# Macaron block on one core: the attention's c rows turned on TensorE instead of VectorE, with new engine orders over pairs of units

**Trace summary.** One profiled execution on the slowest core, in us unless ns is written; L12 is line 12 of the kernel. 1 busy time (PEld: TensorE's weight loads), 2 busy tenths in 40 slices (PEclk: granted clock), 3 DMA queues, 4 the chain that ended last, 5 costly groups with the idle time before them and its releaser, 6 DMA issues.

```text
span 737.7 us, 12810 instructions
## 1 busy us (share of the span) xinstructions
PE 644.2 (87%) x2920; PEld 416.8 (57%) x2920; DVE 632.6 (86%) x1767; ACT 481.0 (65%) x872; POOL 228.2 (31%) x254
## 2 busy tenths in 40 slices
PE   1799936998998998999999999989989988996997
PEld 0599824655555555555555555555555543446996
DVE  7677767999999999999999999999999994376776
ACT  2333415887888888878878888878888875123332
POOL 6100003344444435443444443434444341000000
PEclk9999958899999999999999999999999999998999
DMA  7000016545556545565554655445565440000000
GB/s 225 14 1 2 0 32 139 144 128 121 140 132 162 131 100 149 120 160 121 131 133 116 157 131 146 128 115 140 132 162 130 102 115 0 1 0 1 16 14 28
DMA packets 60308, 72.29 MB, mean 98 GB/s; under 512 B 7680, under 2 KB 31488, under 8 KB 60288
## 3 DMA queue, kind: packets, MB, share of 16 engines
q1 hardware_dynamic: 57632, 70.81, 38.2%
q10 hardware_dynamic: 2656, 1.25, 0.7%
HBM read 4.40 MB, written 1.05 MB: 7 GB/s over the span
## 4 chain that ended last, share of the span: by engine, by line
DVE 57%; PE 24%; issue 14%; ACT 2%; DVEq 1%; DMA 1%; SPq 0%; ACTq 0%
DVE bmax L744 20%; DVE oT L794 8%; DVE bsum L736 6%; PE psB L904 6%; DVE st L778 5%; PE psY L904 3%; DVE st L779 3%; PE psA L1106 3%; PE psA L869 2%; PE psA L871 2%; PE psA L870 2%; DVE st L753 2%; DVE ctile L784 2%; DVE st L783 2%; DVE nm L748 1%
## 5 line engine op out<-in xcount | busy, mean ns | idle before, releaser
L345 POOL TENSOR_TENSOR half<-e_sb 128x512 f32<-128x512 f32 x128 | 163.6, 1278 | 206.7 <-ACT e_sb L444 200.2
L444 ACT ACTIVATE e_sb<-psA,nm 128x512 f32<-128x512 f32 x256 | 162.1, 685 | 8.6 <-DVE nm L748 5.0
L744 DVE TENSOR_REDUCE bmax<-psA 128x16 f32<-128x1024 f32 x128 | 154.3, 1205 | 3.6 <-PE psA L982 2.6
L455 ACT ACTIVATE pT<-psB 128x512 f32<-128x512 f32 x256 | 139.0, 597 | 3.7 <-PE psB L1000 3.7
L1000 PE MATMUL psB<-q_lc,k_hb 81*128 81x512 f32 x256 | 91.5, 439 | 37.0 <-ACT q_lc L500 36.8
L961 PE MATMUL psY<-pT,v_st 128*64 128x512 f32 x512 | 123.8, 605 | 0.0
L991 PE MATMUL psB<-q_hh,k_hl 128*128 128x512 f32 x256 | 95.3, 412 | 1.7 <-ACT pT L455 1.7
L1000 PEld LDWEIGHTS psB<-q_lc,k_hb 81*128 81x128 f32 x256 | 41.4, 191 | 91.3 <-ACT q_lc L500 64.5
L415 ACT ACTIVATE e_sb<-psA 128x512 f32<-128x512 f32 x72 | 42.6, 598 | 74.5 <-PE psA L871 72.1
L500 ACT ACTIVATE q_lc<-oT 17x512 fp32r<-17x512 f32 x64 | 40.0, 626 | 76.9 <-DVE oT L794 76.8
L977 PE MATMUL psA<-k_hl,q_hh 128*128 128x512 f32 x256 | 81.7, 400 | 4.9 <-DMA k_hl<-qk_pair 2.2
(11 more groups left out here) (130 smaller groups left out, 971.7 us busy)
## 6 DMA issues: line engine op xcount, KB each, us to landing
q_hh<-qk_pair SPq DMA_DIRECT2D x128, 128.0 KB, 2.3
k_hl<-qk_pair SPq DMA_DIRECT2D x128, 128.0 KB, 2.3
q_lc<-qk_pair SPq DMA_DIRECT2D x64, 128.0 KB, 2.3
k_hb<-qk_pair SPq DMA_DIRECT2D x64, 128.0 KB, 2.3
v_st<-v_next SPq DMA_DIRECT2D x32, 256.0 KB, 2.6
xs_hi<-xT_hi SPq DMA_DIRECT2D x15, 256.0 KB, 2.3
xs_lo<-xT_lo SPq DMA_DIRECT2D x15, 256.0 KB, 2.4
x<-in_L_attn_x SPq DMA_DIRECT2D x4, 256.0 KB, 3.9
```

Source lines behind the costliest of these rows:

```text
L345: pool.tensor_tensor(hv, ev[:, :, 0:BLK // 2], ev[:, :, BLK // 2:BLK], ALU.add)\
L444: ins = nc.scalar.activation(e_sb[:, g, (q % 2) * S:(q % 2 + 1) * S], psA[:, q, :], ACT.Exp, bias=nm[:, k % 2, q:q + 1])
L455: nc.scalar.activation(pTs[u_k][:, k, :], psB[k % 2][:, :], ACT.Exp)\
L744: step(V.tensor_reduce(bmax_n[:, g * 2 * NBLK:(g + 1) * 2 * NBLK], psA[:, 2 * g:2 * g + 2, :].rearrange("p t (j k) -> p (t j) k", k=BLK), ...
```

**Old kernel.**

- median of 3 runs: 740.54 us (740.34 to 740.72)
- profiled execution: 739.53 us, span 737.7 us
- TensorE busy (weight loads apart): 644.2 us, 87%
- VectorE busy: 632.6 us, 86%
- ScalarE busy: 481.0 us, 65%
- GpSimd busy: 228.2 us, 31%
- chain that ended last, by engine: VectorE 57%, TensorE 24%, issue 14%, ScalarE 2%

**Computes.**

```python
def step(carry, kv):                       # over 8 blocks of 64 keys
    o, m, l = carry
    s = jnp.einsum('bhnqd,bhkd->bhnqk', qb, kj) * scale
    m_new = jnp.maximum(m, s.max(axis=-1))
    p = jnp.exp(s - m_new[..., None])
    alpha = jnp.exp(m - m_new)
    l_new = alpha * l + p.sum(axis=-1)
    o_new = (alpha[..., None] * o + jnp.einsum('bhnqk,bhkd->bhnqd', p, vj)) / l_new[..., None]
    return ((o_new, m_new, l_new), None)
```

**Change tried.** The four VectorE transposes per unit go. `ctile` becomes as wide as `q_lc` is tall (81), with c in the same columns as its rows there, and TensorE turns it in four transposes of 128 queries each into bank 2 of psA, the first bank of the scores' second half. ScalarE copies rows 64 to 80 of that bank into `q_lc`. The second half of a later unit's scores now waits for that copy, and the transposes wait until the exponentials of the next unit's scores have been read. The orders of the three engines over a pair of units are laid out anew.

```diff
--- before.py
+++ after.py
@@ -76,8 +76,6 @@
         w_raw = oT[:, 0:NH * F]
         router_raw = oT[:, 2048:2048 + P]
         block_raw = oT[HD:CR, 8192:8192 + S]
-        ctT = [oT[HD + n * SUB:HD + (n + 1) * SUB, (B * PAIRS - 1) * S:B * PAIRS * S]
-               for n in range(2)]
         xs_hi = sb("xs_hi", [D, S], fp32r)
         xs_lo = sb("xs_lo", [D, S], fp32r)
         w_hi = sb("w_hi", [D, 2, P], fp32r)
@@ -113,7 +111,7 @@
         nm = sb("nm", [P, 2, QT])
         tiny = sb("tiny", [P, 1])
         st = sb("st", [P, 5, QT * NBLK])
-        ctile = sb("ctile", [P, QT, SUB])
+        ctile = sb("ctile", [P, QT, CR])
 
 
         psA = ctx.enter_context(nc.psum_tensor("psA", [P, 4, S], fp32))
@@ -148,7 +146,7 @@
 
         s_ps = sem("s_ps"); nm_s = sem("nm_s"); e_s = sem("e_s"); half_s = sem("half_s")
         bsum_s = sem("bsum_s"); ln_in = sem("ln_in"); ln_s = sem("ln_s")
-        c_s = sem("c_s"); cT_s = sem("cT_s")
+        c_s = sem("c_s"); cT_ps = sem("cT_ps"); cT_s = sem("cT_s")
         sT_ps = sem("sT_ps"); pT_s = sem("pT_s"); o_ps = sem("o_ps"); o_s = sem("o_s")
         zT_ps = sem("zT_ps"); zT_s = sem("zT_s"); z_ps = sem("z_ps"); z_s = sem("z_s")
         out_s = sem("out_s")
@@ -495,30 +493,29 @@
                 def c_rows(k):
                     m = unit(i, s + k)
                     if is_unit(m):
-                        act.wait_ge(c_s, m + 1)
+                        act.wait_ge(cT_ps, m + 1)
                         past(act, sT_ps, QT * (m - NU + 1))
-                        nc.scalar.activation(q_lc[(s + k) % NU][HD:CR, :], ctT[k % 2][0:CR - HD, :],
-                                             ACT.Copy)\
-                            .then_inc(cT_s, 1)
+                        nc.scalar.activation(q_lc[(s + k) % NU][HD:CR, :], psA[HD:CR, QT // 2, :],
+                                             ACT.Copy).then_inc(cT_s, 1)
 
                 weighted(0, 0)
+                logs(1)
                 weighted(0, 1)
+                q_hi()
                 exps(2, 0)
-                logs(1)
-                q_hi()
                 exps(2, 1)
-                last_output()
                 weighted(0, 2)
+                k_hi()
                 weighted(0, 3)
                 c_rows(1)
-                k_hi()
                 weighted(1, 0)
                 weighted(1, 1)
+                last_output()
                 exps(3, 0)
                 logs(2)
+                exps(3, 1)
                 weighted(1, 2)
                 weighted(1, 3)
-                exps(3, 1)
                 c_rows(2)
                 v_part()
 
@@ -778,21 +775,12 @@
                     step(V.tensor_tensor(lsum, lsum, dd, ALU.subtract))
                     step(V.tensor_tensor_scan(back[:, ::-1], reset1[:, ::-1], lsum[:, ::-1], 0.0,
                                               ALU.mult, ALU.add))
-                    V.tensor_tensor(ctile[:, :, 1:1 + NBLK].bitcast(fp32r), each(nm_m), tiles(back),
+                    past(dve, cT_ps, m)
+                    V.tensor_tensor(ctile[:, :, C0:C0 + NBLK].bitcast(fp32r), each(nm_m), tiles(back),
                                     ALU.subtract)
                     step(V.tensor_tensor(tiles(c), each(nm_m), tiles(back), ALU.subtract))
-                    step(V.tensor_tensor(ctile[:, :, 1 + NBLK:1 + 2 * NBLK].bitcast(fp32r), tiles(c),
-                                         ctile[:, :, 1:1 + NBLK], ALU.subtract))
-
-                def rows(k):
-
-                    m = unit(i, s + k)
-                    if is_unit(m):
-                        past(dve, cT_s, m - 1)
-                        to = ctT[k % 2].rearrange("r (t a i) -> r a t i", t=QT, i=SUB)
-                        for a in range(P // SUB):
-                            ins = V.transpose(to[:, a], ctile[a * SUB:(a + 1) * SUB, :, :])
-                        ins.then_inc(c_s, 1)
+                    V.tensor_tensor(ctile[:, :, C0 + NBLK:CR], tiles(c), ctile[:, :, C0:C0 + NBLK],
+                                    ALU.subtract).then_inc(c_s, 1)
 
                 def q_lo():
                     if is_pair(p):
@@ -807,28 +795,26 @@
                         V.tensor_tensor(qk_pair[:, 3, :].bitcast(fp32r), psM[:, :], qk_pair[:, 2, :],
                                         ALU.subtract).then_inc(k_lo_s, 1)
 
+                prefix_maxima(1)
                 sums(1, 0)
-                prefix_maxima(1)
+                differences(1)
+                sums(1, 1)
+                running_sums(1)
                 maxima(2, 0)
-                sums(1, 1)
-                differences(1)
-                running_sums(1)
                 maxima(2, 1)
+                q_lo()
                 weights(1)
-                q_lo()
+                sums(2, 0)
                 prefix_maxima(2)
-                rows(1)
+                k_lo()
+                sums(2, 1)
                 maxima(3, 0)
-                k_lo()
-                sums(2, 0)
-                sums(2, 1)
-                differences(2)
                 running_sums(2)
                 maxima(3, 1)
+                differences(2)
                 weights(2)
-                rows(2)
-
-            TURN_MARKS = NU * 8
+
+            TURN_MARKS = NU * 7
             for i in (-1, 0):
                 for s in range(0, NU, 2):
                     pair_of_units(i, s)
@@ -973,6 +959,8 @@
                     if g == 0:
                         pe.wait_ge((qk0_s, qk1_s)[k % 2], 16 * QK_DMAS * (pair(i, s + k) + 1))
                     past(pe, e_s, 2 * n + g - 1)
+                    if g == 1:
+                        past(pe, cT_s, n - 1)
                     for q in (2 * g, 2 * g + 1):
                         T.matmul(psA[:, q, :], q_hh[tn][:, q * P:(q + 1) * P], k_hl[tn][:, :],
                                  start=True, stop=False)
@@ -1014,6 +1002,17 @@
                         for k in range(QT // 2, QT):
                             pe.wait_ge(pT_s, QT * unit(i, s - 1) + k + 1)
                             product((s // 2 + 1) % 2, k)
+
+                def turn_c(k):
+                    m = unit(i, s + k)
+                    if is_unit(m):
+                        pe.wait_ge(c_s, m + 1)
+                        if is_unit(unit(i, s + k + 1)):
+                            pe.wait_ge(e_s, 2 * m + 4)
+                        for q in range(QT):
+                            ins = T.transpose(psA[0:CR, QT // 2, q * P:(q + 1) * P], ctile[:, q, :],
+                                              ident[:, :])
+                        ins.then_inc(cT_ps, 1)
 
                 p = pair(i, s + 4)
 
@@ -1055,27 +1054,29 @@
                 scores(2, 0)
                 scoresT(0, 1)
                 add_c(0, 0)
+                scores(2, 1)
                 add_c(0, 1)
-                scores(2, 1)
                 project_q()
                 scoresT(0, 2)
+                last_products()
                 scoresT(0, 3)
-                last_products()
                 add_c(0, 2)
+                project_k()
                 add_c(0, 3)
+                turn_c(1)
+                scoresT(1, 0)
                 scores(3, 0)
-                project_k()
-                scoresT(1, 0)
                 scoresT(1, 1)
                 add_c(1, 0)
                 add_c(1, 1)
                 scores(3, 1)
                 scoresT(1, 2)
+                scoresT(1, 3)
                 project_v()
-                scoresT(1, 3)
                 add_c(1, 2)
                 add_c(1, 3)
                 first_products()
+                turn_c(2)
 
             def turn_others():
```

**Forecast.** VectorE was taken to bound the attention at 15.7 us a pair, then TensorE at 15.0 to 15.4; 0.5 us saved a pair, 16 us in all, gave 725 us, with 8 chances in 10 for 714 to 739.

**After the run.** The edit cost 6.1% of the run time.

The changed kernel takes 786.33 us (786.12 to 787.51, 4 runs) against 740.63 us for the kernel before in the same series: a ratio of 1.061, 95% interval 1.057 to 1.065. It is 46 us slower, where 725 us had been forecast.

The account below looks back on a forecast made before the run.

Parts of the forecast that it names:

- The bound moves from VectorE to TensorE, and only the difference is won: Attention: VectorE's 15.7 us a pair gives way to TensorE's 15.0 to 15.4, saving 0.3 to 0.7 us a pair.
- The price of the turn on TensorE: TensorE, attention: four transposes between products cost 0.45 to 0.5 us, so 0.9 to 1.0 us a pair.
- It leaves VectorE 12.5 us a pair: VectorE, attention: two times 1.26 us of transposes go from every pair, leaving 12.5 us of its 15.0.
- Walking through the new orders with these durations, each transpose finds its c tile finished: TensorE's transposes: c tile finished and exponentials read about half a microsecond before TensorE comes; the rows' copy (0.63 us) hides.
- little slack at the end of the pair: End of a pair, where ScalarE's last exponentials, VectorE's weights and TensorE's transposes meet: orders seem to close, with little slack.
- The strongest way to the other side: TensorE stops before each transpose for exponentials or c, 0.5 us or more; pair 16.0 us, kernel 750; chance of slower 0.12.

**Why the prediction was wrong.**

**The main cause.** The changed kernel is slower because its new orders run GpSimd's two halving adds of a pair's last unit at the same time as two of VectorE's steps that make c (L775 and L776 of the changed kernel, a subtraction and a scan of 128 x 32 with both inputs in SBUF), and TensorE has to wait for c just there. The steps take 1.14 and 1.28 us in place of 0.18 and 0.23, which is 2.0 us, and TensorE stands idle 2.0 to 2.2 us in each pair of 17.06 us, before it turns the c of the pair's second unit (the second turn). With those adds cut to one column of 32 the steps took 0.19 and 0.23 us, the wait was gone and the kernel took 716.2 us in place of 786.3; 32 waits of 2.1 us make 67 of these 70. With nothing cut, but the adds held back until c was made, it took 750.7. Some 4 to 5 us of the 46 are lower clock behind such waits. The orders of three engines were changed together; no run changed ScalarE's alone, so that its order is the one that brings the adds there is read from the timelines.

**"The bound moves from VectorE to TensorE, and only the difference is won": right as a mechanism, but not reached.** TensorE's own work was put at 15.0 to 15.4 us a pair. With GpSimd's adds for the last unit cut, the pair took 14.9 us with TensorE busy for 119.2 of 120 us, and the kernel was 3.6% faster than before. In the changed kernel as it stands neither engine sets the pace by its work: over 120 us TensorE is busy 105.35 and VectorE 106.14.

**The price of the turn on TensorE: right.** 0.45 to 0.5 us per four transposes was forecast, 0.41 to 0.50 us was measured. With the turn on TensorE and the old orders the kernel took 732.15 us, 1.5% less than before. So the slowdown comes with the orders and not with the place of the turn.

**"It leaves VectorE 12.5 us a pair": wrong.** The sum took 2.52 us of transposes away and left all else as it was. Measured were 106.14 us of 120, which is 15.1 us in a pair of 17.06. The prediction has no term for how long VectorE's steps stand still in another order. But the trace of before already showed the two steps (there L778 and L779) at 0.34 to 0.93 and up to 0.69 us over 240 to 600 us, and whenever one was long, it ended within 0.1 us after a GpSimd add or subtraction. GpSimd's and VectorE's timelines of the kernel before:

```profile
398.26 1.27 POOL L345 TENSOR_TENSOR half<-e_sb 128x512 f32<-128x512 f32 x1 [3.64 <-ACT e_sb L444]
```

```profile
398.66 0.92 DVE L778 TENSOR_TENSOR st<-st 128x32 f32<-128x32 f32 x1
399.62 0.22 DVE L779 TENSOR_TENSOR_SCAN st<-reset,st 128x32 f32<-128x32 f32 x1
```

The length of the steps depends on what GpSimd does meanwhile, and so on the order of ScalarE's exponentials, which release GpSimd. The new order has exponentials, logarithm, exponentials in a row (416.76 to 419.40), so the two adds run back to back from 418.18 to 420.72, and the two steps start at 418.35.

**"Walking through the new orders with these durations, each transpose finds its c tile finished": this is the step that failed.** The walk carried the durations of the old order into the new one and put the wait for c at nothing. That was right for the first turn of a pair, which waited for nothing. Before the second turn TensorE waited 2.0 or 2.2 us. The walk had "little slack at the end of the pair", and 2.0 us of standing still fell exactly there. VectorE's steps for the first unit's c are stretched too, by 1.0 us, and that costs TensorE nothing: when only the second unit's stretch was taken away, the wait vanished though the first's remained.

**"The strongest way to the other side", TensorE waiting in order for c, at 750 us: the right place and the wrong size.** It was given 0.5 us or more a turn, with nothing in the rows behind that number, and named as a stop in order and not as a stretched step. It was 0 before the first and 2.0 to 2.2 us before the second, so a pair took 17.06 us and not 16.0. A chance of 0.12 for slower was too small for orders in which three engines meet without slack.

**Late waits have a part, which doesn't stand by itself.** With the adds of the pair's other unit cut instead, which leaves the collision, TensorE's wait was still 1.5 us and the kernel took 759.1 us, slower than before. The two cuts gained 70 and 27 us, which don't add up, since TensorE's own work ends them at 14.9 us a pair. With the last unit's adds held back until c was made (750.7 us), the collision left the steps before the second turn, but it fell on other steps of the next pair, and TensorE waited 0.9 to 1.2 us before the first turn instead.

That the cut lightens GpSimd's work in general is not the cause: on the kernel before the same cut gave 8.5 us. What was not tried is a halving add of full length that reads nothing from SBUF. So that a shared SBUF path is the reason, and not some other coupling of the two engines, is not shown by a run. The trace shows steps with two SBUF inputs stopped until the add ends, and a one-input reduction beside them unchanged at 0.69 us. The page SBUF — State Buffer of the Trainium skill, section Who interferes with whom, states both cases: with two SBUF inputs VectorE contends with a GpSimd instruction that reads SBUF, with at most one, outside its two-port modes, it does not.

**What to carry to other kernels.**

A small instruction's length in one order isn't its length in another: before laying out orders anew, look for steps whose time varies (here 0.19 to 0.93 us for one size) and find out which engine's work lies beside the long ones. When work moves off an engine, walk the new order with the engines that are off the path too, GpSimd above all where VectorE has steps with two SBUF inputs, and keep such steps out of its busy stretches if another engine waits for them. And change one thing at a time: here moving the turn alone gained 1.5%, and the orders laid out for it lost 7% (732 to 786 us).

**What the runs showed of the hardware that had not been expected.**

- VectorE's 128 x 32 subtraction and scan with two SBUF inputs took 0.18 and 0.22 us alone, and 1.14 and 1.28 us when a GpSimd add of 128 x 512 from SBUF was under way; they ended within 0.1 us of that add's end. A VectorE reduction of 128 x 512 with one SBUF input took 0.66 to 0.69 us with and without GpSimd work beside it, and a subtraction of 128 x 512 with one input in PSUM and one in SBUF took 0.66 to 0.69 us with GpSimd work beside all or part of it.
- Behind 23 of the 26 waits of 2.0 to 2.2 us between 180 and 620 us of the changed kernel the granted clock stayed at 1.00 (the level of 2.4 GHz). Behind the other three it was 0.50 (the level of 1.2 GHz) for 3.4 us, and two pairs in a row took 35.3 to 35.6 us around such a place in place of 33.8. In the kernel with the new orders and VectorE's turn, a wait of 1.86 us was followed by 3.8 us at a mean granted clock of 0.55, most of it at the lower level, and the products followed each other by 0.43 instead of 0.23 us. The runs don't tell what makes the difference.
